# Reading the expert numbers of all slot tiles into TensorE's registers ahead of the loop

### Which function is being tuned?

```python
x = x + attn_a(layernorm(x))          # linear attention, no softmax
x = x + ffn(layernorm(x))             # first feed-forward, 1024 tokens on each core
x = x + attn_b(layernorm(x))          # softmax attention, 16 heads
x = x + ffn(layernorm(x))             # second feed-forward, the core's own 512 tokens

def ffn(x, Wg, W1, W2, W3):           # 8 experts, D 128, hidden 352, top 2
    topk_scores, topk_idx = top_k(xt @ Wg.T, 2)
    y = einsum("teh,edh->ted", silu(xt @ W1[e]) * (xt @ W2[e]), W3)
    out = sum over the two chosen experts of score * y
```

### What was edited?

TensorE waits for the expert numbers and loads them all, one register for each slot tile, ahead of the transpose of the first tile. In the loop it uses the registers.

```diff
+            pe.wait_ge(expert_ready, 1)
+            experts = [pe.value_load(expert[0:1, j:j + 1], min_val=0, max_val=E - 1) for j in range(S)]
             transpose_x(0)
-            pe.wait_ge(expert_ready, 1)
-            experts = {}
             for j in range(S + 2):
                 if j < S:
-                    e = pe.value_load(expert[0:1, j:j + 1], min_val=0, max_val=E - 1)
-                    experts[j] = e
                     pe.wait_ge(xt_copied, j + 1)
                     for n, (bank_of, ready, freed) in enumerate(((p_gate, gate_ready, silu_done), (p_up, up_ready, mult_done))):
                         if j >= 2:
                             pe.wait_ge(freed, j - 1)
                         nc.tensor.matmul(bank_of[j % 2][:, 0:HID], xt[j % 2][:],
-                                         c.w_in[:, bass.ds(e, 1), n, :].rearrange("p a h -> p (a h)"), start=True, stop=True).then_inc(ready, 1)
+                                         c.w_in[:, bass.ds(experts[j], 1), n, :].rearrange("p a h -> p (a h)"), start=True, stop=True).then_inc(ready, 1)
```

### What did one profiled run look like?

One profiled execution on the slowest core, in us unless ns is written; L12 is line 12 of the kernel. 1 busy time (PEld: TensorE's weight loads), 2 busy tenths in 40 slices (PEclk: granted clock), 3 DMA queues, 4 the chain that ended last, 5 costly groups with the idle time before them and its releaser, 6 DMA issues. The chain is left out here.

```text
span 352.7 us, 5248 instructions; the slowest of 8 cores (324.2 to 352.7 us)
## 1 busy us (share of the span) xinstructions
PE 287.0 (81%) x1714; PEld 194.3 (55%) x1714; DVE 185.4 (53%) x493; ACT 142.5 (40%) x317; POOL 100.1 (28%) x109
## 2 busy tenths in 40 slices
PE   7489988959788830687999999999999797987960
PEld 3366554647566620344766666676666553756650
DVE  6637552323233315488888778888831451422322
ACT  1103203323233320479657757766677301322320
POOL 9300025655646430107101102000000006464450
PEclk9788869998989985599899999999999858998995
DMA  7960101111101013002000200200000001110113
GB/s 189 330 239 21 41 7 45 39 38 38 47 30 46 30 40 109 2 0 45 16 2 2 59 2 0 62 2 1 2 2 1 31 1 37 37 46 30 39 36 92
DMA packets 6713, 16.19 MB, mean 46 GB/s; under 512 B 1760, under 2 KB 2912, under 8 KB 6688
## 3 DMA queue, kind: packets, MB, share of 16 engines
q1 hardware_dynamic: 4256, 10.88, 10.4%
q0 software_dynamic: 2432, 4.99, 4.5%
HBM read 10.75 MB, written 3.54 MB: 41 GB/s over the span
## 5 line engine op out<-in xcount | busy, mean ns | idle before, releaser
L1054 DVE TENSOR_REDUCE s_row_max<-s_bank 128x1 f32<-128x512 f32 x128 | 80.6, 683 | 14.7 <-PE s_bank L1183 14.6
L993 ACT ACTIVATE s_prob<-s_bank 128x512 f32<-128x512 f32 x128 | 69.0, 607 | 31.1 <-PE s_bank L1211 30.4
L726 PE MATMUL f_bank<-w_in,f_xt 128*128 x152 | 57.9, 507 | 15.4 <-ACT f_xt L565 12.1
L651 DVE TENSOR_TENSOR hid<-hid,f_bank 128x352 f32<-128x352 f32 x38 | 19.8, 521 | 80.5 <-PE f_bank L726 51.3
L1211 PE MATMUL s_bank<-s_q_st,k_pad 128*128 128x256 f32 x256 | 56.0, 308 | 0.8 <-ACT s_whole L980 0.6
L533 POOL DMA_INDIRECT f_x_slot<-x_rows,f_x_index x38 | 36.8, 970 | 63.1 <-DVE f_x_index L640 52.1
L1183 PE MATMUL s_bank<-k_pad,s_q_st 128*128 128x512 f32 x128 | 52.7, 426 | 1.9 <-DVE s_row_max L1054 1.5
L1211 PEld LDWEIGHTS s_bank<-s_q_st,k_pad 128*128 128x128 f32 x256 | 43.8, 192 | 18.2 <-ACT s_prob L993 8.5
L538 POOL DMA_INDIRECT y_rows<-f_y_slot,f_y_index x38 | 37.3, 981 | 44.9 <-ACT f_y_slot L579 40.4
L726 PEld LDWEIGHTS f_bank<-w_in,f_xt 128*128 128x128 f32 x152 | 27.4, 200 | 28.8 <-issue 21.5
L742 PE MATMUL f_bank<-w_out,f_hid_t 128*128 x228 | 33.4, 284 | 4.1 <-ACT f_y_slot L579 4.1
(11 more groups left out here) (135 smaller groups left out, 285.5 us busy)
## 6 DMA issues: line engine op xcount, KB each, us to landing
w_in<-in_w_in SPq DMA_DIRECT2D x4, 704.0 KB, 11.0
w_out<-in_w_out SPq DMA_DIRECT2D x2, 768.0 KB, 15.6
k_pad<-s_k_st SPq DMA_DIRECT2D x12, 128.0 KB, 2.4
f_y_in<-y_rows SPq DMA_DIRECT2D x2, 512.0 KB, 6.1
pack_b<-in_pack_b SPq DMA_DIRECT2D x1, 777.0 KB, 18.3
f_x_slot<-x_rows,f_x_index POOLq DMA_INDIRECT x38, 2.5
y_rows<-f_y_slot,f_y_index POOLq DMA_INDIRECT x38
x<-in_x SPq DMA_DIRECT2D x2, 256.0 KB, 4.5
```

The lines of the kernel that those rows point to most:

```text
L726: nc.tensor.matmul(bank_of[j % 2][:, 0:HID], xt[j % 2][:], c.w_in[:, bass.ds(e, 1), n, :].rearrange("p a h -> p (a h)"), start=True, stop= ...
L993: nc.scalar.activation(prob[n % (2 * GH)][:].rearrange("p a q -> p (a q)"), e_bank(n)[:], ACT.Exp, scale=SCALE).then_inc(exp_done, 1)
L1054: nc.vector.reduce_max(row_max[u % 2][:, t, h, half:half + 1], p_s[n % RING][:], AX_X).then_inc(max_done, 1)
```

### How long did it take before?

| What | Value |
|---|---|
| Time, median of 3 runs | 353.2 us (353.13 to 354.88) |
| The profiled execution | 354.54 us, its span 352.7 us (core 4, the slowest) |
| Spans of the cores | 324.2 to 327.1 us (die 0), 343.7 to 352.7 us (die 1) |
| TensorE matmuls busy | 287.0 us, 81% of the span |
| VectorE, ScalarE, GpSimd busy | 185.4, 142.5, 100.1 us |
| First expert matmul (L726) of the first feed-forward | 54.64 us |
| First and last expert matmul (L726) of the second feed-forward | 295.3 and 337.3 us |
| Granted TensorE clock, 290 to 294, 294 to 298, 298 to 302 us | 1.00, 0.82, 0.75 |
| Four matmuls of L726, in most tiles, and in the tile that starts at 297.48 us | 1.39 us, 2.67 us |

### What was expected?

TensorE was taken to bound the loops over slot tiles, with serial loads added ahead of each first transpose. Sum: 353.2 + 10 + 5.5 + 1 - 1.5 = 368.2 us; predicted 368 us, between 363 and 373.

### What happened to the run time?

Slower: a run takes 6.1% more time than it did.

With all expert numbers loaded ahead of the loop the kernel takes 376.2 us (median of 4 runs, 372.66 to 377.35) against 354.0 us before on the same chip (median of 4 runs, 353.13 to 360.72): a ratio of 1.061, 95% interval 1.048 to 1.074. Some executions of every kernel are slower at a lower granted clock, as the one of 360.72 us is, and the ratios leave such runs out. The change makes the kernel slower by about 22 us. The profiled execution took 372.66 us, its span is 370.8 us (core 4, the slowest). The spans of die 0 are 346.0 to 359.9 us, where 324.2 to 327.1 us stood before; those of die 1 are 358.9 to 370.8 us. The two longest of die 0, cores 0 and 1, were granted a clock of 0.81 between 80 and 120 us, where cores 2 and 3 had 1.00, and their first loop over the slot tiles took 67.6 and 68.0 us against 58.8 and 57.7.

The account below looks back on a forecast made before the run.

Parts of the forecast that it names:

- The bound in the loop: Inside both loops over slot tiles: TensorE bounds, about 2.3 us of matmuls a tile, loads almost wholly hidden behind queued matmuls.
- The cost of one number: Loading one expert number on TensorE's sequencer: roughly 0.5 to 0.55 us, estimated from instruction starts; 0.53 us used for the runs.
- What the wait for the first rows covers: Ahead of each feed-forward's first transpose: waiting for the first gathered tile hides 2.7 to 2.8 us of the loads.
- late start: Ahead of the first tile: warm-up matmuls may still hold the sequencer, adding some 0.5 us to the delay.
- the two starts: First tiles of the two feed-forwards: 23 and 15 serial loads make them come about 10 us and 5.5 us later.
- The clock: First tiles of both feed-forwards: the idle stretch costs granted clock, 1 us more over both stages.
- What the loop gets back: In the loops: of 3.3 us TensorE waited on issue ahead of expert matmuls, the change removes 1.5 us.
- That both delays reach the end: After the loops: both delays, 10 and 5.5 us, count in full, since silu, gather, scatter and final sums follow.

### Why was the prediction wrong?

What was forecast: 368 us, at most 373, from loads at 0.5 to 0.55 us a number, of which some 3 us are covered in each feed-forward. The direction and the mechanism held. The main cause of the measured 22 us is the serial run of loads: with 23 and 15 numbers loaded in one run ahead of the first tile, the first expert matmul came 12.4 us and 7.2 us later on an undisturbed core, 19.6 of the 21.3 us by which its span grew. With eight numbers ahead in each feed-forward the loss was 7.1 us; with two ahead and the others in the loop the kernel took 354.0 us against 352.4, no difference clear of noise.

- **The bound in the loop.** Said: TensorE's matmuls, with the loads hidden behind what is queued. This holds. With the loads moved two tiles early and spread over the loop, the loops took 56.2 and 38.9 us on an undisturbed core, what they took before.
- **The cost of one number. This is the step that failed, by its size.** Said: 0.53 us, read from a single load in the loop as the time from its start to the end of its range check. A row that shows one number by itself does not show when the next load can start. In a run, the starts are 14.5 us apart over 22 steps, 0.66 us each, though the three instructions last 0.30, 0.15 and 0.02 us as before. On 38 numbers the 0.13 us are 5 us. With 0.66 in the place of 0.53 the sum would have been 373 us, the upper end of the range. The Trainium skill, page "DMA: Bandwidth & Descriptors", section "Latency and other measured facts", states a floor of about 600 ns for a `tensor_load`. Here TENSOR_LOAD itself shows 0.30 us, and the whole step 0.66 us. The same row says that the compiler unrolls four times by default to amortize it; here the steps took 0.66 to 0.69 us in runs of eight and still 0.66 us in the run of 23.
- **What the wait for the first rows covers.** Said: 2.7 to 2.8 us in each, less 0.5 us of late start; with 0.53 us a number these terms give 9.9 and 5.8 us for the two starts, where 10 and 5.5 were put into the sum. The first load started 0.2 us behind the start of the cast that writes the numbers, while the warm-up matmuls (matmuls that nothing reads, ahead of the first tile) still ran, so there was next to no late start. With 0.66 us a number and no late start the same terms give 12.4 and 7.2 us, what was measured. Moving the run behind the transpose took the cover away and cost 1.9 us in each feed-forward.
- **The clock.** Said: 1 us over both stages. The loops grew by 1.9 us, 1.5 in the first and 0.4 in the second, where the kernel before already had a tile at the lower clock (2.70 us for its four expert matmuls). The granted clock was 0.50 when the matmuls came back, the lower of its two levels (1.2 GHz), and the first four expert matmuls took 2.71 us and not 1.45. With matmuls among the loads the clock stayed at 1.00, and the loops took 56.3 and 37.6 us, where the kernel before had 56.2 and 38.9. The Trainium skill, page "TensorE: Matmul & The Clock Gate", section "What's actually happening", says that the throttled state is the default and that activity releases it. The two traces agree: 0.50 behind an idle stretch of 12.2 us, and 1.00 where matmuls filled it.
- **What the loop gets back.** Said: 1.5 us of the 3.3 us of issue waits. On core 4 1.5 us of the 3.3 were indeed short gaps behind late down matmuls, and they did go (0.77 us and not 1.26 us from down matmuls to the next expert matmuls), but nothing of it is seen in the time: with the loads moved two tiles early, out of these gaps, the kernel took 354.0 us where the one before took 352.4 on the same chip. The gaps exist only where a tile stalls, as on the cores of die 1; cores 1 to 3 have none. A row of waits from the one core was booked as a gain of the kernel.
- **That both delays reach the end.** This holds: the differences of the stages add up to 21.5 us on a core whose span grew by 21.3.

Put together: 15.5 us were said for the two starts and 19.6 measured, 1 and 1.9 for the clock, and a gain of 1.5 did not come. That is 6.5 of the 8 us by which the time was missed. Another 0.8 us is the base: the kernel before took 354.0 us in the runs that the change was measured against and 353.2 in those that the forecast starts from. The last 0.7 us I can't place; it is less than the runs of the changed kernel differ by, 372.66 to 377.35 us. These terms are those of an undisturbed core, while the time is set by die 1, whose cores are the slowest in every run and have stalls in their loops, here as before: on core 4 the two loops took 72.4 and 46.1 us before and 70.0 and 48.3 us after. What makes those stalls stays open.

### What carries over to other kernels?

Loading registers ahead of a loop is only free for as many as fit into a wait that is there anyway (two did here, eight did not); count them at the distance of two consecutive loads, not at the length of one, since the sequencer dispatches nothing meanwhile. In a loop that is bound by the engine's own work, a load in each turn runs behind what is queued, so moving it ahead of the loop turns a hidden cost into a serial one. Before a gap is booked as a gain, look whether an undisturbed core has it too.

### What was not expected?

- A register load with its range check, one of many in a row, takes 0.66 us of TensorE's sequencer, of which only 0.47 us is shown as instructions.
- With eight numbers ahead TensorE's matmuls were idle for 2.5 us ahead of the first transpose, and the first four expert matmuls then ran at the lower clock, 2.71 us and not 1.45. Behind the 12.2 us of the changed kernel they took the same 2.71 us.
- The warm-up matmuls of the kernel did not hold the sequencer back: the first load started 0.2 us behind the start of the cast of the numbers, at 51.1 us on core 3, while those matmuls ran on until 54.0. So the sequencer ran ahead of them by 2.9 us.
- Matmuls of 384 float32 columns took 0.65 us each at the granted clock of 1.00, about as long as a load, so that with them between the loads the first tiles came 2.2 and 1.0 us later than without, about the 3.1 us that the kept clock gave.
